# Two-layer attention and expert kernel: value products regrouped over a step, weight casts in three parts, context means inside the steps

## The diff under test

The half groups of value products, one in each slot before, are moved: none in slots 2 and 6, two in slots 3 and 7. A large weight piece is cast in three parts in slots 4, 5 and 7, where it was one cast in slot 5; the last two pieces have three casts each, which are spread in the same way. The normalise of batch k + 6 goes from slot 4 to slot 1. The context means leave steps -2 and -1: two batches go into each of eight steps (k = 0 to 7 of the index below), ahead of the value projection, into the free half of its PSUM tile, and DVE copies them out. The middle products and the summary go there too, for indices 9 and 11, from step 14. The centroids are transposed and cut ahead of the second table.

```diff
+PIECE_PARTS = 3
+PART_SLOTS = (4, 5, 7)
+MEAN_STEPS = NB // 2
+MIDDLE_STEP, SUMMARY_STEP = 9, 11
...
-        means = sums[:].rearrange("p g t -> p (g t)")
+        all_sums = sums[:].rearrange("p g t -> p (g t)")
+        two_means = shared[:, 1, 0:2 * C].rearrange("p (c e) -> p c e", c=C)
...
         table_cuts = [(scores_t[:, 2], [w["table_down"][:, a, 0] for a in range(2)]),
-                      (scores_t[:, 0], [w["table_down"][:, a, 1] for a in range(2)]),
-                      (turned_c, [w["centroids"][:, a] for a in range(2)])]
+                      (turned_c, [w["centroids"][:, a] for a in range(2)]),
+                      (scores_t[:, 0], [w["table_down"][:, a, 1] for a in range(2)])]
...
-        def values_of(k, j):
-
-            return (k, 1 + j // 2, j % 2) if j < 6 else (k + 1, 0, j - 6)
-
-        def mean_batches(k, j):
-
-            at = 8 * (k + 2) + j - 3
-            return range(2 * at, 2 * at + 2) if k < 0 and 0 <= at < NB // 2 else range(0)
+        def values_in(k, j):
+
+            if j < 2:
+                return [(k, 1, j)]
+            if j == 3:
+                return [(k, 2, st) for st in range(ST)]
+            if j in (4, 5):
+                return [(k, 3, j - 4)]
+            return [(k + 1, 0, st) for st in range(ST)] if j == 7 else []
+
+        def piece_parts(src, dst):
+
+            n = src.shape[1]
+            ends = [n * i // PIECE_PARTS for i in range(PIECE_PARTS + 1)]
+            return [(src[:, a:b], dst[:, a:b]) for a, b in zip(ends, ends[1:])]
...
@@ tensor: value_rows
+                mean_products(n - 1)
                 for st in range(ST):
                     mm = pe.matmul(shared[:, 0, st * P:(st + 1) * P], context[:, n, st * P:(st + 1) * P], w_qkv[:, 2, :], start=True, stop=True)
                 mm.then_inc(s["v_mm"], 1)
+
+            def mean_products(k):
+
+                if 0 <= k < MEAN_STEPS:
+                    if k == 0:
+                        pe.wait_ge(s["weight"], 2)
+                    for e in range(2):
+                        b = 2 * k + e
+                        pe.wait_ge(s[f"ctx_in{b // CHUNK_B}"], 16)
+                        for c in range(C):
+                            pe.matmul(two_means[:, c, e:e + 1], context[:, b, c * P:(c + 1) * P], weight[:], start=True, stop=True)
+                if k == MIDDLE_STEP:
+                    pe.wait_ge(s["mean_t"], MEAN_STEPS)
...
+                if k == SUMMARY_STEP:
+                    pe.wait_ge(s["mean_t"], MEAN_STEPS + 1)
...
@@ tensor: step
                     pairs(k, j)
-                    n, g, st = values_of(k, j)
-                    if on(n):
-                        values(n, g, st)
+                    if j == 4 and on(k + 1):
+                        value_rows(k + 1)
+                    for n, g, st in values_in(k, j):
+                        if on(n):
+                            values(n, g, st)
...
-                    if j == 4 and on(k + 1):
-                        value_rows(k + 1)
                     if j == 6 and on(k):
                         turn_sums(k)
-                    context_means(mean_batches(k, j))
                     late(k, j)
...
@@ scalar
+            def weights_high(i, at):
+                cuts = weight_piece(dram, w, stage, i)[1]
+                if len(cuts) == 1:
+                    src, dst, scale = cuts[0]
+                    if at == 0:
+                        act.wait_ge(s["piece_scaled"], cuts_before(i) + 1)
+                    src, dst = piece_parts(src, dst[0])[at]
+                    cast = act.activation(dst, src, ACT.Copy)
+                    if at == PIECE_PARTS - 1:
+                        cast.then_inc(s["piece_high"], 1)
+                else:
+                    src, dst, scale = cuts[at]
+                    act.wait_ge(s["piece_scaled"], cuts_before(i) + at + 1)
+                    act.activation(dst[0], src, ACT.Copy).then_inc(s["piece_high"], 1)
...
-                    if j == 4 and on(k + 6):
+                    if j == 1 and on(k + 6):
                         normalise(k + 6)
-                    if j == 5 and 1 <= k <= PIECES:
-                        i = k - 1
-                        for c, (src, dst, scale) in enumerate(weight_piece(dram, w, stage, i)[1]):
-                            act.wait_ge(s["piece_scaled"], cuts_before(i) + c + 1)
-                            act.activation(dst[0], src, ACT.Copy).then_inc(s["piece_high"], 1)
+                    if j in PART_SLOTS and 1 <= k <= PIECES:
+                        weights_high(k - 1, PART_SLOTS.index(j))
...
@@ vector: value_out
+                k = n - 1
+                if 0 <= k < MEAN_STEPS:
+                    dve.tensor_copy(mean_t[:, :, 2 * k:2 * k + 2], two_means).then_inc(s["mean_t"], 1)
+                if k == MIDDLE_STEP:
+                    dve.tensor_copy(middle_t[:].rearrange("p c b -> p (c b)"), shared[:, 1, 0:C * NB]).then_inc(s["mean_t"], 1)
+                if k == SUMMARY_STEP:
+                    dve.tensor_copy(summary[:], shared[0:NB, 1, :]).then_inc(s["summary"], 1)
```

More of the change, by code:

```diff
@@ L161, in front_phase @@
                   "stats", "moments", "base", "rstd", "shift", "xn",
-                  "proj_turned", "proj_cols", "table_turned", "table_high", "table_low", "mean_mm", "mean_t", "summary", "summary_out",
+                  "proj_turned", "proj_cols", "table_turned", "table_high", "table_low", "mean_t", "summary", "summary_out",
                   "qk_mm", "part_high", "part_low", "parts_out", "stack_in", "score_mm", "max_done", "max_turned", "max_cut", "max_out", "max_in",
@@ L282, in step @@
                     sp.dma_start(rows[0:EXPERTS, TABLE_K], dram["L0_ffn_centroids"]).then_inc(s["rows_in"], 16)
-                if k == LAST:
+                if k == SUMMARY_STEP + 2:
                     sp.wait_ge(s["summary"], 1)
@@ L365, in values @@
                         pe.wait_ge(s["v_done"], n + 1)
-                    if n == 0:
-                        pe.wait_ge(s["mean_t"], 1)
-                    elif g == 0:
+                    if g == 0 and n > 0:
                         pe.wait_ge(s["sums_evac"], n)
@@ L396, in value_rows @@
                 mm.then_inc(s["v_mm"], 1)
+            def mean_products(k):
[9 more added lines that the diff above has]
+                    pe.wait_ge(s["mean_t"], MEAN_STEPS)
+                    pe.wait_ge(s["proj_bias_in"], 32)
+                    pe.wait_ge(s["factors"], 2)
+                    for e in range(C):
+                        out = shared[:, 1, e * NB:(e + 1) * NB]
+                        for c in range(C):
+                            pe.matmul(out, proj_cols[:, 0, c, e * P:(e + 1) * P], mean_t[:, c, :], start=(c == 0), stop=False)
+                        pe.matmul(out, biases[:, 0, e * P:(e + 1) * P], factors[:, 0, :], start=False, stop=True)
+                if k == SUMMARY_STEP:
+                    pe.wait_ge(s["mean_t"], MEAN_STEPS + 1)
+                    for c in range(C):
+                        pe.matmul(shared[0:NB, 1, :], middle_t[:, c, :], proj_cols[:, 1, c, :], start=(c == 0), stop=False)
+                    pe.matmul(shared[0:NB, 1, :], factors[:, 1, :], biases[:, 1, :], start=False, stop=True)
             def turn_sums(n):
@@ L413, in turn_back @@
                 mm.then_inc(s["backed"], 1)
[L415 to L423, removed]
             def late(k, j):
@@ L440, in late @@
                     for kk in range(TABLE_K):
-                        mm = pe.transpose(table_cuts[j][0][:, kk * P:(kk + 1) * P], rows[:, kk, j::C], t["ident"][:])
+                        mm = pe.transpose(table_cuts[2 * j][0][:, kk * P:(kk + 1) * P], rows[:, kk, j::C], t["ident"][:])
                     mm.then_inc(s["table_turned"], 1)
-                    if j == C - 1:
+                    if j == 0:
                         for c in range(C):
@@ L446, in late @@
                         mm.then_inc(s["table_turned"], 1)
[L447 to L462, removed]
             pe.wait_ge(s["ident"], 2)
@@ L545, in sums_out @@
                     act.wait_ge(s["turned"], n)
-                act.activation(out_sums[:].rearrange("p g t -> p (g t)"), means, ACT.Copy).then_inc(s["sums_evac"], 1)
+                act.activation(out_sums[:].rearrange("p g t -> p (g t)"), all_sums, ACT.Copy).then_inc(s["sums_evac"], 1)
+            def weights_high(i, at):
[12 more added lines that the diff above has]
+                    act.activation(dst[0], src, ACT.Copy).then_inc(s["piece_high"], 1)
             def late(k, j):
@@ L553, in late @@
                 if k == -1 and j in (0, 1):
-                    for i, (src, dst) in list(enumerate(table_cuts))[j:2 * j + 1]:
+                    for i, (src, dst) in list(enumerate(table_cuts))[2 * j:2 * j + 2]:
                         act.wait_ge(s["table_turned"], i + 1)
                         act.activation(dst[0], src, ACT.Copy, scale=UP).then_inc(s["table_high"], 1)
[L557 to L565, removed]
             normalise(0)
```

(4 more changed lines are left out.)

## What the kernel has to compute

```python
x = x + xattn(layernorm(x), ctx, mask, Wq, bq, Wk, bk, Wv, bv)      # 16 heads, 256 x 256 scores each, 16 batches
x = x + moe(layernorm(x), ...)                                       # 2 shared and 16 routed experts, top 4
x = x + l1_xattn(layernorm(x), ctx, decay, W_in, b_in, W_out, ...)   # below
x = x + l1_ffn(layernorm(x), ...)                                    # product keys and a gated MLP

def xattn(target, source, ...):       # per head
    dot = (q^T k) / sqrt(head_dim)                  # masked
    return softmax(dot) @ v

def l1_xattn(Z, kv, decay, W_in, b_in, W_out, ...):
    xs = kv @ W_in^T + b_in
    states = scan(s = sigmoid(decay) * s + xs_t)                     # over the rows of a batch
    summary = mean(states @ W_out^T + b_out)                         # one row for each batch
    return layernorm(Z + summary) * gamma + beta
```

## Baseline

| | before |
|---|---|
| time, median of 3 runs | 834.78 us (827.46 to 835.44) |
| profiled execution | 836.67 us, span 834.8 us |
| PE busy | 709.0 us (85%) |
| DVE busy | 554.7 us (66%) |
| ACT busy | 448.6 us (54%) |
| POOL busy | 305.3 us (37%) |
| PE, DVE, ACT busy in 120 to 140 us | 12.82, 13.76, 13.70 of 20 us, granted clock 0.83 |
| PE, DVE, ACT busy in 30 to 60 us | 26.81, 19.37, 7.69 of 30 us, granted clock 1.00 |

### Its profile

How to read it: one execution, slowest core, us unless ns; L and a number is a source line. 1 busy time by engine, 2 the same in 40 slices (tenths; PEclk the granted TensorE clock), 3 DMA queues, 4 the chain that set the end, 5 groups by cost and what they waited for, 6 DMA issues and landing times.

```text
span 834.8 us, 14807 instructions
## 1 busy us (share of the span) xinstructions
PE 709.0 (85%) x5653; PEld 411.4 (49%) x5653; DVE 554.7 (66%) x1182; ACT 448.6 (54%) x788; POOL 305.3 (37%) x232
## 2 busy tenths in 40 slices
PE   3788675676777785899999999989999897899996
PEld 1552222222222232576676666666666464566654
DVE  4668686777868852754469748955975865665645
ACT  2136676767756555775585667556553423334231
POOL 3000744547321001454458436744652412122120
PEclk9999897888978778899999999999999999999999
DMA  4722223332231002200100100010000000000000
GB/s 139 223 59 77 76 83 88 94 100 86 78 85 56 18 3 78 82 2 1 45 1 1 46 1 1 1 46 1 1 2 2 0 6 21 1 26 1 26 1 26
DMA packets 38925, 35.11 MB, mean 42 GB/s; under 512 B 6180, under 2 KB 34376, under 8 KB 38728
## 3 DMA queue, kind: packets, MB, share of 16 engines
q1 hardware_dynamic: 38856, 34.17, 13.6%
HBM read 25.49 MB, written 8.68 MB: 41 GB/s over the span
## 4 chain that ended last, share of the span: by engine, by line
PE 42%; DVE 12%; ACT 3%; issue 3%; POOL 0%; DVEq 0%; ACTq 0%; POOLq 0%
PE ps_o L1138 11%; PE ps_h L1119 11%; PE ps_h L1180 6%; PE ps_o L1194 2%; PE ps_turn L1180 2%; PE ps_o L1221 2%; PE ps_turn L1206 2%; DVE act_h L1550 2%; PE ps_side L1153 1%; DVE w L1676 1%; ACT w L1387 1%; DVE mix_stats L1562 1%; PE ps_turn L1213 1%; DVE gate_rows L1538 1%; DVE y L1588 1%
## 5 line engine op out<-in xcount | busy, mean ns | idle before, releaser
L653 DVE TENSOR_REDUCE neg_max<-scores 128x2 f32<-128x512 f32 x256 | 164.3, 680 | 67.7 <-PE scores L324 66.7
L539 ACT ACTIVATE probs<-scores_t 128x512 f32<-128x512 f32 x256 | 140.0, 597 | 86.6 <-PE scores_t L340 83.8
L1808 POOL TENSOR_TENSOR hidden<-act_h,hidden 128x512 f16<-128x512 f32 (+1 forms) x100 | 119.9, 1200 | 128.0 <-ACT hidden L1354 127.7
L1138 PE MATMUL ps_o<-w,hidden 128*128 128x256 f16 x1056 | 131.6, 273 | 0.0
L1119 PE MATMUL ps_h<-x_t,w 128*128 128x512 f16 x528 | 128.3, 379 | 0.0
L372 PE MATMUL sums<-probs,v_wide 128*32 128x256 f32 x1024 | 98.8, 465 | 33.6 <-ACT out_sums L546 30.9
L1550 DVE TENSOR_TENSOR act_h<-act_h,gates 128x512 f32<-128x512 f32 x88 | 71.8, 816 | 73.4 <-ACT act_h L1343 71.5
L1138 PEld LDWEIGHTS ps_o<-w,hidden 128*128 128x128 f16 x1056 | 103.3, 98 | 24.8
L1343 ACT ACTIVATE act_h<-ps_h,b 128x512 f32<-128x512 f32 x88 | 60.8, 690 | 86.5 <-PE ps_h L1119 85.8
L324 PE MATMUL scores<-stack 25*128 25x256 f16 x512 | 60.6, 320 | 38.3 <-DVE neg_max L653 18.5
L1814 POOL TENSOR_TENSOR hidden<-act_h,hidden 128x512 f16<-128x512 f32 x32 | 38.4, 1202 | 143.5 <-ACT hidden L1375 143.5
(11 more groups left out here) (209 smaller groups left out, 1093.7 us busy)
## 6 DMA issues: line engine op xcount, KB each, us to landing
parts_room<-part SPq DMA_DIRECT2D x48, 128.0 KB, 2.0
stack<-parts_room SPq DMA_DIRECT2D x64, 96.0 KB
stage<-in_L_ffn_routed_w_dram SPq DMA_DIRECT2D x8, 704.0 KB, 4.3
x<-in_x_dram SPq DMA_DIRECT2D x4, 512.0 KB, 6.9
context<-in_ctx_dram SPq DMA_DIRECT2D x4, 512.0 KB, 6.9
summary<-summary_room SPq DMA_DIRECT2D x1, 2048.0 KB, 7.2
out_dram<-x SPq DMA_DIRECT2D x8, 256.0 KB, 2.2
stage<-in_L_ffn_gate_w_dram SPq DMA_DIRECT2D x4, 256.0 KB, 3.2
```

The source lines that it names most:

```text
L539: act.activation(probs[:, (4 * n + g) % 3, r], scores_t[:, (16 * n + u) % 3, :].rearrange("p (s t) -> p s t", s=ST), ACT.Exp, scale=HD ** ...
L653: dve.tensor_reduce(neg_max[:, n % 2, at:at + ST], scores[:, (16 * n + u) % 3, :].rearrange("p (s t) -> p s t", s=ST), AX.X, ALU.max, nega ...
L1138: mm = pe.matmul(ps_o[:, q // 2, q % 2, :], hidden[0:rows, n % BUFS, a, q * P:(q + 1) * P], rhs, start=(i == 0 and k == 0 and q % 2 == 0), ...
L1808: pool.tensor_tensor(hidden[0:rows, n % BUFS, 1], act_h[0:rows, n % BUFS], hidden[0:rows, n % BUFS, 0], ALU.subtract).then_inc(s["h_low"], 1)
```

## Expected

The prediction took the attention phase's lockstep of PE, ACT and DVE as the bound, with weight casts the largest hold. From 834.8 us it took 6.4 (means), 2.4 (tables) and 1.0 (casts): 825 us, range 809 to 835.

## Measured

The kernel now needs 1.0% more time.

The changed kernel is slower: 841.59 us (median of 19 runs, 838.24 to 849.50) beside 835.44 us of the kernel before (19 runs, 827.41 to 842.87). The ratio is 1.0102, with a 95% interval of 1.0068 to 1.0136. The profiled execution took 839.05 us.

A forecast was written before the change was run, and what follows sets the result against it.

The forecast's parts named there:

- the sum: Whole kernel: 834.8 less 6.4 (means), 2.4 (tables) and 1.0 (casts) gives 825.0 us; regrouped values and summary products count nothing.
- the rival on the slower side: Steps with means not hidden (15 us), last cast thirds in slot 7 (4.6 us): about 844 us; chance of slower 0.08.
- The casts in three parts: Weight casts in the attention steps: 1 us saved, from the last two pieces; the first third waits about 2.1 us for scaling.
- the chain: At a strided cast: from scaling's end at 126.50, two thirds and the exponents end at 129.86, where the whole cast ended.
- holds that vanish: PE's four holds of 4.86 us behind strided casts, 19 us in all; if they vanish, near 808 us; not expected.
- The start of the pipeline: Ahead of the steps: means leaving PE give 6.4 us, reordered tables 2.4 us.
- 6.4 us for the means: Ahead of the steps: context means leave PE, some 0.8 us saved in each of 8 slots, 6.4 us.
- 2.4 us for the tables: Ahead of the steps: reordered tables remove most of the 2.35 us wait for the centroids, 2.4 us.
- hide behind the cast holds: In eight steps: means, 1.87 us each at most, come back beside the values' projection, expected hidden by PE's cast holds.

## Looking back

### Why the prediction was wrong

The main cause of the slower time is ACT's normalise of batch k + 6, which the change moved from slot 4 to slot 1 of a step (a step of the attention pipeline has eight slots). It overwrites one of two buffers, and the queries and keys that read that buffer are made by PE in slot 2 of the same step. So ACT stood still there, up to 3.3 us at a time, with ready exponents behind it, and PE then waited for those. With that one line put back the changed kernel took 819.35 us instead of 841.59, 22.2 us less (about 20 by the ratios to the kernel before). That line alone, in the kernel before, made it 2.9% slower (interval 1.6 to 4.2%). A third buffer, with the normalise left in slot 1, took the wait away and gave 821.44 us. That the wait is the cause is shown by these runs. How it comes to cost more than PE's waits for exponents is known only in part, and the size is less firm than the sign: with the means put back ahead of the steps, the same line cost 9.1 us (832.49 us with the wait, 823.43 without).

The Trainium skill, "PSUM — Partial Sum Buffer", section "Engine vs sequencer instructions", says that the queues of ScalarE, VectorE and GpSimd are strict first in, first out. The trace agrees: transposed scores that were done at 138.04 us got their exponents at 140.80, right behind the normalise that had waited 2.31 us.

Point by point:

- **The normalise was not priced, and was put in the wrong slot.** The prediction put the first third of a cast "behind ACT's normalise, which ends at 124.43", in slot 4. The diff takes the normalise out of that slot. This is the step that failed: the move had no term in the sum, and none in the rival on the slower side, which named means that are not hidden and the last thirds of the casts in slot 7. Read with its wait, the diff showed it: the count waited for is that of batch k + 4, made in slot 2. The term missing from the sum measured 22.2 us, and it turned a faster kernel (819.35 us without it) into a slower one.
- **The casts in three parts were sized at 1 us and measured 12.4** (about 9 by the ratios): with the normalise back, single casts took 831.77 us and casts in parts 819.35 us. The argument was that what the cast saves turns into waiting for POOL's scaling. That wait exists: with the normalise back, ACT waited 7.4 us in four casts, 2.1 us at most, as forecast. But the hold of PE until ACT had evacuated the sums was 13.1 us with the parts and 27.0 us with single casts. A timeline of the kernel with the normalise back shows both at a strided cast:

```profile
108.31 7.55 POOL L795 TENSOR_SCALAR stage<-stage 128x1408 f32<-128x1408 f32 x1
...
115.90 1.23 ACT L564 ACTIVATE w<-stage 128x448 f16<-128x448 f32 x1 [1.76 <-POOL stage L795]
...
117.03 1.07 ACT L548 ACTIVATE probs<-scores_t 128x512 f32<-128x512 f32 x2
...
117.76 0.39 PE L336 MATMUL scores<-stack 25*128 25x256 f16 x2 [0.87 <-ACT probs L548]
...
119.10 0.60 ACT L555 ACTIVATE out_sums<-sums 128x512 f32<-128x512 f32 x1
...
119.75 1.11 PE L442 MATMUL ps_shared<-ident,out_sums 128*128 128x128 f32 x4 [1.38 <-ACT out_sums L555]
```

  From the end of the scaling (115.86) to the end of the evacuation (119.70) it takes 3.84 us, beside 3.95 us before (126.50 to 130.45): on that chain nothing is saved, as computed. But PE waits 0.87 and 1.38 us in it instead of 4.86 in one piece, since ACT serves it between the parts. The prediction took the chain for the price and did not ask what PE does during it. How the 12.4 us divide between this place, the contiguous casts and the last two pieces was not tried. For holds that vanish, the prediction's own terms give 807 us and not 808; they did not vanish.
- **The start of the pipeline was nearly right in size, but the tables' part was too large.** The sum gave it 6.4 us for the means and 2.4 us for the tables. With the normalise back, the second cut of the maxima by DVE, which every step makes once, came at 59.4 us, 7.7 us ahead of the 67.0 before. With the means put back as well it came at 66.2 us: the means' leaving brought 6.8 us, the tables and all else there 0.8 us, each read from one execution. The 2.35 us wait of PE for the centroids is gone from the timeline after, but the score product that stood there waits 2.02 us for DVE's maxima instead. With the means put back as well, the kernel took 823.43 us, 4 us more, with ratios that overlap (0.9881 and 0.9857), so it is not shown how much of the start's gain reaches the end.
- **The means were expected to hide behind the cast holds.** With the normalise back they took 8.4 us of PE in the steps, with 4.5 us of PE's waits ahead of them, and their place makes no difference that the times resolve (819.35 us in the steps, 823.43 ahead of them). Whether it was the cast holds that hid them was not tried. With the wait, putting them back brought 832.49 us instead of 841.59, with intervals that overlap. So it stays open whether the wait costs more where the means are in the steps.

### What to carry to other kernels

When an instruction moves to another slot of a pipeline, read its waits in the order of the engine that answers them: a wait that was two slots old can become a wait for something that is still ahead, and then everything behind it on the engine stands too. A long operation on an engine that others lean on can be cut into parts between its services, which here brought 9 to 12 us, although the chain through it got no shorter in the place shown. If a write must be early, another buffer can buy the place: here a third one brought the same time as the old slot.

### What the runs showed of the hardware

The wait cost more than PE's idle time shows. Between 66 and 325 us PE waited 11.9 us for exponents in the changed kernel and 2.6 us with the normalise back, 9.3 us less, but the kernel gained 22.2 us. In the two profiled executions the span fell by 17.8 us, from 837.3 to 819.5. Of that, 14.1 us are time in which PE's 5653 matmuls were busy (713.9 and 699.8 us), and only 3.7 us are idle time of PE. The same line moved in the kernel before made the span 21.0 us longer (834.8 to 855.8), and 17.9 us of it are busy time of the same 5653 matmuls (709.0 to 726.9). So by the profile, which models the ends of matmuls, most of the price is in slower matmuls. The value products, in the changed kernel and with the normalise back, from the groups of the first 345 us:

```profile
L382 PE MATMUL sums<-probs,v_wide 128*32 128x256 f32 x1024 | 100.5, 500 | 0.2 <-ACT probs L548 0.2
```

```profile
L382 PE MATMUL sums<-probs,v_wide 128*32 128x256 f32 x1024 | 93.2, 468 | 0.2 <-ACT probs L548 0.2
```

that is 500 and 468 ns each. The granted clock of TensorE says the same, by stretches (busy time and count of PE, PEld, DVE, ACT, POOL, then the clock, the DMA share and GB/s). After:

```profile
60.00:120.00 60.00, 48.57 (x476) 21.56 (x473) 42.42 (x89) 36.73 (x68) 19.92 (x5) 0.72 0.27 79
120.00:180.00 60.00, 44.43 (x476) 18.68 (x478) 41.91 (x88) 41.15 (x73) 30.07 (x7) 0.77 0.27 79
```

With the normalise back:

```profile
60.00:120.00 60.00, 45.70 (x542) 20.88 (x535) 47.88 (x100) 43.90 (x81) 25.15 (x5) 0.87 0.32 91
120.00:180.00 60.00, 45.88 (x552) 20.27 (x551) 47.83 (x102) 43.94 (x82) 31.04 (x8) 0.87 0.32 93
```

A clock of 0.72 over a stretch is a mixture of the two levels, 1.2 and 2.4 GHz: two matmuls of score products (x2 in a row) stand with 0.28 us in some places of these stretches and with 0.39 us in others. The Trainium skill, "TensorE: Matmul & The Clock Gate", section "What's actually happening", says that the array's clock is throttled by default and released by activity. The rows agree in direction: from 400 us on, where PE of the kernel before is busy for 408.73 of 435 us, the granted clock is 0.99, and between 120 and 180 us, where it is busy for 40.45 of 60 us, it is 0.83.

How the wait lowers the clock is not shown. PE's idle time hardly grew, and score products right behind a wait of 1.32 us (at 121.80 us of the changed kernel) still took 0.28 us. Nor does the wait always go with the lowest clock: between 66 and 325 us the clock was 0.78 in the changed kernel and 0.83 with the normalise back, 0.84 and 0.78 in the kernel before without and with the move, but 0.84 too with the means put back and the wait kept. That the lower clock is a result of the wait rests on the runs in which one line was changed.

The clock's row is not to be trusted in the first 60 us. It reads 1.00 in the changed kernel and 0.78 with the normalise back, although such two matmuls take 0.39 to 0.45 us from 50 to 60 us in both. In the kernel before, where 1.00 is read for 30 to 60 us, they take 0.39 us at 56.24, and eight products of the means took 1.87 us there; in a later step (at 113.16 us with the normalise back) eight took 1.05 us.
